# Mixture tiles of 256 rows with a weight-stationary first layer from two split weight buffers

**Profile.** The page is one execution under the profiler, slowest core; times in us unless marked ns, Lnnn a source line. Parts: engine busy times, 40 slices in busy tenths (PEclk is TensorE's granted clock), DMA queues, the critical chain, the costliest instruction groups (busy, mean ns, idle before and its releaser), DMA issues.

```text
span 770.0 us, 14259 instructions
## 1 busy us (share of the span) xinstructions
PE 584.1 (76%) x3610; PEld 506.0 (66%) x3611; DVE 549.0 (71%) x1237; ACT 284.0 (37%) x553; POOL 361.1 (47%) x372
## 2 busy tenths in 40 slices
PE   6978879889779846766540299999999999999200
PEld 3867778778678735666540188888888888888100
DVE  7569999999999988999658355444444444444395
ACT  2542234335243312213155034344434444443294
POOL 2204555547677776777766612222222222222296
PEclk8988989999897967667765599999999999999755
DMA  8141100011111120111114212222222222221583
GB/s 300 36 94 38 28 29 28 28 28 56 49 55 35 32 77 31 56 56 55 60 47 130 78 50 70 68 68 68 68 68 68 68 68 68 63 67 55 213 327 136
DMA packets 32105, 58.16 MB, mean 76 GB/s; under 512 B 5709, under 2 KB 21224, under 8 KB 31552
## 3 DMA queue, kind: packets, MB, share of 16 engines
q1 hardware_dynamic: 24288, 38.87, 16.1%
q0 software_dynamic: 6480, 17.77, 6.7%
q10 hardware_dynamic: 1296, 1.05, 0.5%
HBM read 32.21 MB, written 23.94 MB: 73 GB/s over the span
## 4 chain that ended last, share of the span: by engine, by line
PE 36%; POOL 19%; issue 19%; DVE 13%; DMA 2%; ACT 1%; DVEq 1%; POOLq 0%; SPq 0%; ACTq 0%
POOL rows_in L791 7%; PE psA L616 4%; PE psA L617 4%; PE psC L616 4%; PE psA L620 4%; PE psC L620 4%; PE psC L617 4%; PE psB L677 4%; POOL wval L662 4%; DVE raw L947 3%; PE psT L677 2%; PE psA L612 2%; POOL w1l L810 2%; DVE wval L662 2%; POOL ln_var L751 2%
## 5 line engine op out<-in xcount | busy, mean ns | idle before, releaser
L551 POOL DMA_INDIRECT rows_back<-ysb,xid x71 | 68.1, 959 | 214.3 <-DVE xid L505 206.4
L1443 PE MATMUL psC<-con,wval 128*128 128x128 f32 x896 | 117.0, 298 | 5.2 <-POOL wval L662 3.6
L1443 PEld LDWEIGHTS psC<-con,wval 128*128 128x128 f32 x896 | 115.5, 214 | 5.4 <-issue 5.3
L486 DVE TENSOR_TENSOR xgl<-psT,xgh 128x256 fp32r<-128x256 f32 x71 | 30.2, 425 | 117.4 <-ACT xgh L434 117.4
L662 POOL TENSOR_TENSOR wval<-fw,V 128x1536 f32<-128x1536 f32 x32 | 95.5, 3004 | 16.7 <-DVE fw L987 13.5
L935 DVE TENSOR_TENSOR prod<-Q,K 128x1792 f32<-128x1792 f32 (+1 forms) x32 | 84.0, 2630 | 0.2
L616 PE MATMUL psC<-w2l,hTh 128*128 x284 | 76.1, 302 | 0.0
L448 ACT ACTIVATE hr<-psA 128x512 f32<-128x512 f32 x71 | 42.5, 599 | 75.6 <-PE psA L620 75.6
L617 PE MATMUL psC<-w2h,hTh 128*128 x284 | 70.0, 280 | 0.0
L616 PE MATMUL psA<-w1l,xgh 128*128 x142 | 69.3, 488 | 0.0
L791 POOL DMA_INDIRECT rows_in<-xr,slots x56 | 56.4, 1006 | 23.7 <-issue 19.2
(11 more groups left out here) (197 smaller groups left out, 1272.5 us busy)
## 6 DMA issues: line engine op xcount, KB each, us to landing
xg<-rows_in SPq DMA_DIRECT2D x71, 129.0 KB, 2.2
yp<-rows_back SPq DMA_DIRECT2D x16, 512.0 KB, 10.0
xs<-in_x SPq DMA_DIRECT2D x4, 1024.0 KB, 11.3
w1r<-in_w SPq DMA_DIRECT2D x8, 512.0 KB, 3.6
w2r<-in_w SPq DMA_DIRECT2D x8, 512.0 KB, 3.9
out_x<-fin SPq DMA_DIRECT2D x8, 512.0 KB, 2.6
rows_in<-fill SPq DMA_DIRECT2D x11, 129.0 KB, 3.4
rows_back<-ysb,xid POOLq DMA_INDIRECT x71, 2.5
```

Source lines behind the costliest of these rows:

```text
L551: nc.gpsimd.indirect_dma_start(rows_back, bass.IndirectOffsetOnAxis(ap=xid[:, k:k + 1], axis=0), ysb[:, k, :], None).then_inc(s_yst[k], 16)
L1443: mm = nc.tensor.matmul(psW[:, (i * C + c) * P:(i * C + c + 1) * P], wval[:, c, w * D + i * P:w * D + (i + 1) * P], ident, start=(w == 0), ...
```

**Timings so far.**

- median of the timed runs: 772.8 us
- profiled execution: own time, span: 771.83 us, 770.0 us
- mean granted TensorE clock: 0.858
- busy over the span: PE 584.1 us, DVE 549.0, POOL 361.1, ACT 284.0
- transfers: 58.16 MB in 32,105 packets
- first transpose of the mixture, last matmul: 437.2 us, before 720 us
- after 720 us (combining, normalizing, storing): PE idle to the end at 770
- split of the hidden rows to `hTh` in ACT, to `hTl` in DVE, 512 columns: 587 ns, 692 ns

**Reference program.**

```python
raw_gate = softmax(einsum('btd,de->bte', x, gate))
topk_scores, topk_idx = top_k(raw_gate, 2)             # E = 8
gate_topk = mask * raw_gate / sum(mask * raw_gate)
h = relu(einsum('btd,edh->beth', x, W1) + b1)          # D = 256, H = 512
expert_out = einsum('beth,ehd->betd', h, W2) + b2
out = einsum('bte,betd->btd', gate_topk, expert_out)
x = x + layernorm(out)
```

**Patch.** A tile has 256 rows (two blocks of 128), so there are at most 39. The first layer takes 128x128 pieces of `w1` as the stationary operand and 256 transposed rows as the moving one; its result is hidden columns by rows, so the hidden rows need no transpose, and the bias is added by ScalarE in the relu. `w1` is split in each tile, into two buffers. The row buffers `xg`, the ids `xid` and the results `ysb` have two places where they had four. Only `w2` is split ahead.

```diff
-    ROOM = N + P
-    TILES = N * TOPK // P + E - 1
+    BLOCKS = 2
+    TM = BLOCKS * P
+    ROOM = N + TM
+    TILES = N * TOPK // TM + E - 1
...
-        xg = sb(ctx, "xg", [P, 4, RW])
-        xid = sb(ctx, "xid", [P, 4], I32)
-        ysb = sb(ctx, "ysb", [P, 4, D])
+        w1h = sb(ctx, "w1h", [P, 2, EW], F32R)
+        w1l = sb(ctx, "w1l", [P, 2, EW], F32R)
+        xg = sb(ctx, "xg", [P, 2, BLOCKS, RW])
+        xid = sb(ctx, "xid", [P, 2, BLOCKS], I32)
+        ysb = sb(ctx, "ysb", [P, 2, BLOCKS, D])
...
             def load_rows(j, k):
-                need(sp, s_xgp, j - 3)
-                need(sp, s_xid, j - 3)
+                k = k % 2
+                need(sp, s_xgp, j - 1)
+                need(sp, s_xid, j - 1)
...
-                sp.dma_start(xg[:, k, :], rows_in[ds(first, P), :]).then_inc(s_xg[k], 16)
+                sp.dma_start(xg[:, k, :, :], blocks(rows_in[ds(first, TM), :])).then_inc(s_xg[k], 16)
...
+            def tile_weights_high(j, k):
+                e = act.value_load(jobs[0:1, 0, ds(j, 1)], min_val=0, max_val=E - 1)
                 k = k % 2
+                need(act, s_h, 2 * j - 2)
+                need(act, s_tl, j - 1)
+                nc.scalar.copy(w1h[:, k, :], w1r[:, ds(e * EW, EW)]).then_inc(s_th, 1)
+
+            def hidden_parts(j, k):
...
+                for n in range(2):
+                    act.wait_ge(s_h, 2 * j + n + 1)
+                    need(act, s_hTl, 2 * j + n - 1)
+                    for f in (2 * n, 2 * n + 1):
+                        at = (f % 2) * TM
+                        mv = nc.scalar.activation(hr[n][:, f % 2, :], psH[k][n][:, at:at + TM], ACT.Relu,
+                                                  bias=b1T[:, ds(e * FC + f, 1)])
+                    mv.then_inc(s_hr, 1)
+                    act.wait_ge(s_hr, 2 * j + n + 1)
+                    need(act, s_y, j - 1)
+                    nc.scalar.copy(hTh[:, k, 2 * n:2 * n + 2, :], hr[n]) \
+                      .then_inc(s_hTh, 1)
+
+            run_steps(act, TILES, [(0, tile_weights_high), (0, rows_high), (1, hidden_parts)], 4)
...
+            def tile_weights_low(j, k):
...
+                nc.vector.tensor_tensor(w1l[:, k, :], w1r[:, ds(e * EW, EW)],
+                                        w1h[:, k, :].bitcast(F32), ALU.subtract).then_inc(s_tl, 1)
...
             def number(j, k):
...
                 apart(v, (s_xoff, 3 * j + 3),
-                      (s_yst[k], 4 * (j - k)))
-                nc.vector.tensor_tensor(xid[:, k:k + 1], xoff[:, 2:3], xg[:, k, D:D + 1],
+                      (s_yst[k], 8 * BLOCKS * (j - k)))
+                nc.vector.tensor_tensor(xid[:, k, :], xoff[:, 2, :], xg[:, k, :, D],
                                         ALU.add).then_inc(s_xid, 1)
...
             def copy_out(j, k):
+                k = k % 2
                 v.wait_ge(s_y, j + 1)
-                need(v, s_yst[k], 4 * (j - k))
-                nc.vector.tensor_copy(ysb[:, k, :], psC[k % 2][:, 0:D]).then_inc(s_ys, 1)
-
-            run_steps(v, TILES, [(0, rows_low), (2, hidden_low), (3, copy_out), (1, number), (1, weights)],
+                need(v, s_yst[k], 8 * BLOCKS * (j - k))
+                nc.vector.tensor_copy(ysb[:, k, :, :].rearrange("p b d -> p (b d)"), psC[k][:, :]) \
+                  .then_inc(s_ys, 1)
+
+            run_steps(v, TILES, [(0, tile_weights_low), (0, rows_low), (1, hidden_low), (3, copy_out), (1, number), (1, weights)],
                       4, 4)
...
             def scatter_back(j, k):
                 apart(pool, (s_xid, j + 1), (s_ys, j + 1))
...
+                for b in range(BLOCKS):
+                    nc.gpsimd.indirect_dma_start(
+                        rows_back, bass.IndirectOffsetOnAxis(ap=xid[:, k, b:b + 1], axis=0),
+                        ysb[:, k, b, :], None).then_inc(s_yst[k], 16)
...
             def hidden(j, k):
...
+                for f in range(FC):
+                    bank = psH[k][f // 2][:, (f % 2) * TM:(f % 2 + 1) * TM]
+                    for c in range(KC):
+                        w = slice(c * F + f * P, c * F + f * P + P)
+                        nc.tensor.matmul(bank, w1l[:, k, w], xgh[:, k, c, :], start=(c == 0), stop=False)
+                        nc.tensor.matmul(bank, w1h[:, k, w], xgh[:, k, c, :], start=False, stop=False)
+                        mm = nc.tensor.matmul(bank, w1h[:, k, w], xgl[:, k, c, :], start=False,
+                                              stop=(c == KC - 1))
+                    if f % 2:
+                        mm.then_inc(s_h, 1)
...
             def outp(j, k):
                 apart(pe, (s_ys, j - 1),
-                      (s_hTh, j + 1))
...
+                      (s_hTh, 2 * j + 2))
...
+                for b in range(BLOCKS):
...
+                    nc.tensor.matmul(bank, sel[:, ds(e * P, P)], bias[:, :], start=True, stop=False)
+                    for f in range(FC):
+                        w = ds(e * EW + f * D, D)
+                        nc.tensor.matmul(bank, hTh[:, k, f, rows], w2l[:, w], start=False, stop=False)
+                        nc.tensor.matmul(bank, hTh[:, k, f, rows], w2h[:, w], start=False, stop=False)
...
-            run_steps(pe, TILES, [(0, load_code), (0, turn_rows), (2, turn_hidden), (1, hidden), (2, outp)], 4, 4)
+            run_steps(pe, TILES, [(0, load_code), (0, turn_rows), (1, hidden), (2, outp)], 4, 4)
```

More of the change, by code:

```diff
@@ L124, in build @@
         gates = sb(top, "gates", [P, TOPK, NT])
-        jobs = sb(top, "jobs", [1, 3, TILES], I32)
         mark = sb(top, "mark", [P, TILES])
-        past = sb(top, "past", [P, TILES])
+        past = sb(top, "past", [P, BLOCKS * TILES])
+        tile_rows = past.rearrange("p (j b) -> p j b", b=BLOCKS)[:, :, 0]
+        ebase = sb(top, "ebase", [P, E])
         tails = sb(top, "tails", [1, E], I32)
+        b1T = sb(top, "b1T", [P, E * FC])
         fill = sb(top, "fill", [P, RW])
@@ L259, in build @@
         slots = sb(ctx, "slots", [P, 2, TOPK, G], I32)
-        lend = [V[:, :], NT * D + F + D]
+        lend = [V[:, :], NT * D + D]
+        jobs = carve(1, 3, TILES).bitcast(I32)
         gw = carve(P, 5, NT)
         cnt = carve(P, 6, E)
-        at = NT * D + (F + D + E * P) // 2
+        at = NT * D + (D + E * P) // 2
+        hr = [carve(P, 2, TM), K[:, at + TILES * E:at + TILES * E + 2 * TM]
+              .rearrange("p (c m) -> p c m", c=2)]
+        assert at + TILES * E + 2 * TM <= (NT + 2 * PAD) * D
         jcmp = K[:, at:at + TILES * E].rearrange("p (j e) -> p j e", e=E)
@@ L279, in build @@
         s_tail = [sem(f"tails_filled{n}") for n in range(2)]
-        s_wlast = sem("last_expert_weights_loaded1")
         s_wraw = [sem(f"expert_weights_loaded{n}") for n in range(2)]
-        s_whi = [sem(f"weights_high{n}") for n in range(2)]
-        s_wlo = [sem(f"weights_low{n}") for n in range(2)]
+        s_whi, s_wlo = sem("w2_high"), sem("w2_low")
+        s_th, s_tl = sem("tile_weights_high"), sem("tile_weights_low")
         s_bias = sem("bias_step")
         s_braw = sem("biases_loaded")
-        s_xg = [sem(f"tile_rows_loaded{n}") for n in range(4)]
+        s_xg = [sem(f"tile_rows_loaded{n}") for n in range(2)]
         s_xoff, s_xid = sem("tile_id_step"), sem("tile_ids")
@@ L292, in build @@
         s_hr = sem("hidden_relu")
-        s_hTp = sem("hidden_transposed")
+        s_b1 = sem("hidden_bias_loaded")
         s_hTh = sem("hiddenT_high")
@@ L297, in build @@
         s_ys = sem("tile_out_copied")
-        s_yst = [sem(f"tile_out_scattered{n}") for n in range(4)]
+        s_yst = [sem(f"tile_out_scattered{n}") for n in range(2)]
         s_yp = [sem(f"results_loaded{n}") for n in range(8)]
@@ L308, in build @@
         ctx = ExitStack()
-        w1h = sb(ctx, "w1h", [P, E * EW], F32R)
+        w2h = sb(ctx, "w2h", [P, E * EW], F32R)
         sb(ctx, "gap_q", [P, NT * RW - E * EW])
-        alias = ExitStack()
         halo = 2 * PAD * D
[L313 to L318, removed]
+        w1r = sb(ctx, "w1r", [P, E * EW])
+        bias = sb(ctx, "bias", [P, D], BF16)
         sel = sb(ctx, "sel", [P, E * P], BF16)
-        used = (F + D + E * P) // 2
+        used = (D + E * P) // 2
         sb(ctx, "gap_k", [P, halo - used])
         alias = ExitStack()
-        sb(alias, "skip_v", [P, E * EW])
-        braw = sb(alias, "braw", [3 * E, F + D])
+        w2r = sb(alias, "w2r", [P, E * EW])
+        braw = sb(alias, "braw", [3 * E, D])
         alias.close()
@@ L327, in build @@
         sb(ctx, "gap_v", [P, halo])
-        w2h = sb(ctx, "w2h", [P, E * EW], F32R)
-        xg = sb(ctx, "xg", [P, 4, RW])
-        xoff = sb(ctx, "xoff", [P, 3])
-        xid = sb(ctx, "xid", [P, 4], I32)
-        xgh = sb(ctx, "xgh", [P, 2, KC, P], F32R)
-        xgl = sb(ctx, "xgl", [P, 2, KC, P], F32R)
-        ysb = sb(ctx, "ysb", [P, 4, D])
-        hr = sb(ctx, "hr", [P, 2, F])
-        hTh = sb(ctx, "hTh", [P, 2, FC, P], F32R)
-        hTl = sb(ctx, "hTl", [P, 2, FC, P], F32R)
+        w1h = sb(ctx, "w1h", [P, 2, EW], F32R)
```

(207 more changed lines are left out.)

34 lines of the change are left out of this document (16 added, 18 removed).

**After the run.** Change in run time: +46.6%.

The kernel takes 1133.23 us (median of 4, 1131.79 to 1135.03) against 772.86: ratio 1.466, interval 1.4641 to 1.4679. It is slower by 360 us, 8 us beyond the predicted range.

A forecast was written before the change was run, and what follows sets the result against it. A closed chain through two-deep rows, ids and results was to bound the mixture: 14.6 us a tile, 511 us for 35 tiles, some 45 for the rest; from 435 us, with 53 after, 1,044 of span. Predicted 1,045 us, between 960 and 1,125.

The forecast's parts named there:

- TensorE alone would take 6.2 us for a tile of 256 rows, so by its work the kernel would gain: Mixture: PE work scaled by columns from two old tiles, 242 us in all against 274, a gain of 30 us.
- The reuse of the two places closes a chain through all engines, and the chain sets the period: Mixture: ids of tile j wait for scatters of j-2, the load of j+2 for those ids, PE's transposes for the load.
- The sum of that chain, 14.6 us a tile: Mixture: links summed to 13.0 us against 6.2 of PE work; with slow bursts after idle, 14.6 us was taken.
- the 35 tiles that were counted: Mixture: the chain was to bind 35 of 39 tiles, 511 us; the first four and the drain add some 45.
- the span of 1,044 us: Whole kernel: mixture start at 435 us, 511 for bound tiles, some 45 for first four and drain, 53 after the stage.
- two were 0.1 too large: Chain terms: subtraction and result copy, put at 1.4 us, and two scatters until the second has landed, at 3.8.
- Transposes and first layer: Chain's PE link at a tile's start: 3.2 us at full clock, and 1.6 for the clock.
- up to 3 us: Mixture's first layer: the extra time it takes if every PE burst after idle begins at a low clock.
- The id operation, the issue and the load: Chain link: number step, issue and a load of twice the 129 KB, together 3.2 us.
- The relus and the copy: Chain link: the second half's two relus and the copy, 1.4 us, from a 512-column relu that took 0.60.
- Splitting the first layer's weights in the tiles takes a few us from the stage before: Stage before the mixture: weight splits that leave it give a few us back, not more; mixture start put at 435 us.
- The case that every burst begins slow in full: Mixture: PE starts each burst after idle at a low clock, so the first layer takes up to 3 us more.

**Why the direction was right and the time missed.**

The change made the kernel slower by 360 us because it took the rows, ids and results of the mixture's tiles from four places to two. With that the load of the rows of tile j+2 can start only when VectorE has computed the ids of tile j (`number`, the id step). That step stood in its round behind the split of the hidden rows and the result copy, and it waited until the scatters of tile j-2 had landed. TensorE takes the transposes of the next tile first in its round, so it stood still for 8.08 us in each 17.0. Three kernels show it:

- With the ids in four places and nothing else changed the kernel took 984.5 us, 149 us less.
- With the id step also moved ahead of the hidden split it took 759.0 us, another 225 us less, and 1.9% less than the kernel before (ratio 0.981, interval 0.9793 to 0.9826). By the code the move alone can't be made: the copy of a tile's result comes three rounds behind the split of its rows, so an id step at the head of the round has to wait for scatters of four tiles back or it waits for ever.
- The kernel before, with its tiles of 128 rows but rows, ids and results in two places, took 1152.2 us.

The steps of the prediction, one by one:

- **TensorE alone would take 6.2 us for a tile of 256 rows, so by its work the kernel would gain.** Near. With no load late a tile took 6.62 us, of which TensorE was busy for some 6.5, and VectorE's own loop through the scatters took about as long. The wide tile with the weights stationary does take less time, 258 us for 39 tiles against 273 for 71 tiles of 128 rows.
- **The reuse of the two places closes a chain through all engines, and the chain sets the period.** Right. The trace shows its links in the order in which the prediction had them.
- **The sum of that chain, 14.6 us a tile.** This step failed: the period followed through the trace is 17.0, and the 32 tiles from 507 us on follow each other at 17.1 in the mean. Over the 35 tiles that were counted the 2.4 us make 84 us, and the span of 1,044 us would have been 1,128. Three terms were too small, one was left out, and two were 0.1 too large.
  - Transposes and first layer were put at 3.2 us at full clock and 1.6 more for a low one, about half of the "up to 3 us" that the prediction named itself. They took 5.9. TensorE was granted 0.56 in the first 5.84 us after a gap, so nearly all of this work ran at the lower level of 1.2 GHz. With the gap filled by matmuls on constants the granted clock was 1.00, the same stretch took 3.6 us, and the kernel 1061.5 us. So the clock cost 2.3 us in place of 1.6, and the work itself 3.6 in place of 3.2.
  - The handover from VectorE's copy to GpSimd's first scatter, 0.8 us, was in no term.
  - The id operation, the issue and the load took 3.7 us and not 3.2. The load was 2.5 to 2.6 of it. From the end of the id operation to the issue there are 0.9 us, in which SyncE reads the tile's address.
  - The relus and the copy took 1.6 and not 1.4, since two relus of 256 columns take 0.84 us where one of 512 took 0.60.
- **Splitting the first layer's weights in the tiles takes a few us from the stage before.** The size fits: the first transpose came at 432.7 us in place of 437.2. That the splits are the cause was not tried by itself.
- **Chance and range.** Slower had 0.95. The range ended at 1,125 us; it held a period of up to about 16.9 us. The case that every burst begins slow in full was named in words and then halved in the number.

On the clock the trace shows 0.70 in the mean where TensorE was busy for 51% of the time with gaps of 8 us, and 1.00 where the gaps were filled. The Trainium skill, in its page "TensorE: Matmul & The Clock Gate", section "Part 1: The HAM clock gate (the "warmup" mystery)", calls the half clock the default state from which activity releases the array. The trace agrees with that.

Of the transfers in the chain the load, which SyncE issues, took 2.2 us at 129 KB and 2.6 at 258 KB, and a scatter, which GpSimd issues, 2.4 us until it had landed. For DMAs that GpSimd issues the Trainium skill, in its page "DMA: Bandwidth & Descriptors", section "Anatomy of one DMA — SWDGE (gpsimd) path", puts most of a fixed cost of about 2 us on the confirmation that the last byte landed. The 2.4 us fit a fixed cost of that size; what part of them is the confirmation no run here shows.

**What to carry to other kernels.**

When a change cuts a buffer's depth, write down for each reuse which event frees it and where that event stands in its engine's order; if that path leads back to the engine that waits, add up the loop and compare it with the engine's work. Count every handover between engines (here 0.1 to 0.9 us each). Where such a chain leaves TensorE gaps like these (8 us), take the work right behind a gap at the lower clock in full, not by half: here 0.56 was granted over its 5.84 us. The cure can be small: sixteen more bytes a partition for the ids and one step moved up in VectorE's list took 374 us away, with rows and results still in two places.

**What the runs showed of the hardware.**

- A stage in which TensorE is half busy, in bursts of 9 us with 8 us between, had a mean granted clock of 0.69 to 0.72 in every stretch of it from 450 to 1050 us. Within one period it was 0.56 in the first 5.84 us of the burst, 1.00 in its last 2.98 us and 0.69 in the gap. With bursts closer together (mean period 12.5 us) it was 0.80, and without gaps 1.00.
- GpSimd's indirect DMA instruction took 959 ns where VectorE stood waiting. It took 1,065 ns in the mean in the kernel of 759 us (ids in four places, id step moved up) and 1,176 ns in that of 984.5 us (ids in four places alone), where VectorE's work went on beside it. Whether the weight subtractions cause it was not tried.
